# Two attention ramps rearranged: chunk subtractions to VectorE, other places for PE pieces, constants between quads, gathered rows in xn, sums on GpSimd

### What is the reference?

```python
x = x + L0_xattn(layernorm(x), ctx, mask)    # ALiBi slopes, masked softmax
x = x + L0_ffn(layernorm(x))                 # softmax router, each of 8 experts takes its top 256 rows
x = x + L1_xattn(layernorm(x), ctx)          # softmax of q k / sqrt(8)
x = x + L1_ffn(layernorm(x))                 # balanced assignment, 256 rows to each expert

def xattn(q, kv, ...):                       # both layers, without their scale, bias and mask
    wq, wk, wv = split(lin(q, wq_w, wq_b)), split(lin(kv, wk_w, wk_b)), split(lin(kv, wv_w, wv_b))
    attn = softmax(einsum('bhsd,bhtd->bhst', wq, wk))
    return lin(merge(einsum('bhst,bhtd->bhsd', attn, wv)), out_w, out_b)

def L0_ffn(xf):
    G, idx = top_k(softmax(xf @ router_w + router_b).T, 256)
    eo = relu(xf[idx] @ w1 + b1) @ w2 + b2
    return zeros.at[idx].add(eo * G)
```

### What was edited?

It touches five places: `rest` of chunks 4 to 7, 14 and 15 goes from GpSimd to VectorE, and `third` of chunk 12 and 13 to GpSimd; the pieces and the first values take other places between the heads; the constants' work on GpSimd is cut into eight pieces, one after each of the first eight quads, with the late loads issued from GpSimd; the gathered rows of layer 0 go into `xn` where they went into `ks`, and the rows of ones in `ks` are filled once, by VectorE, at the start; three of the four sums of the reloaded accumulators go to GpSimd.

```diff
-        gt = ks[:].rearrange("p a b -> p (a b)")[:, 0:4 * E * AUG].bitcast(F32).rearrange(
-            "p (c d) -> p c d", d=AUG)
+        gt = xn
...
             def first_keys(l):
-                sp.wait_ge(ones_ready, l + 1)
+                if l == 0:
+                    sp.wait_ge(ones_ready, 1)
...
             # sync, attention(l)
-                if l == 0:
-                    late_loads()
...
             # tensor
-            pe.wait_ge(bias_ready, 1)
-            first_values(1)
             def early_piece(k):
-                k == 1: turn_ctx(3)   2: keys(2, 7)    3: first_values(2)   5: turn_x(0, 2)
-                     6: queries(2, 13)   8: keys(3, 11)   9: first_values(3)   11: turn_x(0, 3)   13: queries(3, 16)
+                k == 0: pe.wait_ge(bias_ready, 1), first_values(1)
+                     2: turn_ctx(3)   3: keys(2, 7)    4: first_values(2)   6: turn_x(0, 2)
+                     7: queries(2, 13)   9: keys(3, 11)   10: first_values(3)  11: turn_x(0, 3)   13: queries(3, 16)
             def second_piece(k):
-                k == 1: turn_x(1, 2)   4: second_queries(2)   7: turn_x(1, 3)   10: second_queries(3)
+                k == 5: turn_x(1, 2)   7: second_queries(2)   9: turn_x(1, 3)   11: second_queries(3)
...
             # scalar: the two normed parts go ahead of the second chunk
             second(12)
+            norm_part(1, 2)
+            norm_part(1, 3)
             move_x(1)
             query_part(1)
             second(13)
-            norm_part(1, 2)
-            norm_part(1, 3)
...
             # vector
             def second_rows(c):
                 cols = slice(4 * c, 4 * c + 4)
-                ve.wait_ge(ld_x[c], 32)
-                ve.wait_ge(ld_ctx[c], 32)
-                link(ve.tensor_tensor(x[:, cols, :], x[:, cols, :], on[:, cols, :], ALU.add))
+                if c == 0:
+                    ve.wait_ge(ld_x[c], 32)
+                    ve.wait_ge(ld_ctx[c], 32)
+                    link(ve.tensor_tensor(x[:, cols, :], x[:, cols, :], on[:, cols, :], ALU.add))
+                else:
+                    ve.wait_ge(summed, c)
...
+            link(ve.memset(ks[64:96, :, :].bitcast(F32), TWO_ONES))
+            ve.sem_inc(ones_ready, 1)
             ve.wait_ge(pool_const, 2)
...
                         reduce_head(None, w, h)
-                        if l == 0 and h == 4 - 2 * w:
-                            first_values(2 + w)
+                        k = UH * w + h
+                        if l == 0:
+                            if k in (1, 5, 11):
+                                first_values(1 + (1, 5, 11).index(k))
+                            if k in (4, 8, 10, 14):
+                                rest(4 + (4, 8, 10, 14).index(k))
+                        elif k in (9, 13):
+                            rest(14 + (9, 13).index(k))
...
             ffn()
-            ve.wait_ge(y_ready, E)
-            link(ve.memset(ks[64:96, :, :].bitcast(F32), TWO_ONES))
-            ve.sem_inc(ones_ready, 1)
             second_rows(0)
             inverse_roots(0, 0, 4)
             norm_rows(x, xn, 0)
             second_rows(1)
             second_rows(2)
+            second_rows(3)
             rest(12)
-            second_rows(3)
-            third(12)
             inverse_roots(0, 4, NT)
...
             # gpsimd
+            def late_loads():      # the nine loads that were on sync, issued here after constants()
+            def constant_piece(q): # what followed the small loads in constants(), after quad q
+                0: clear acc_odd   1: load b2, late_b2   2: bias on x[0:8]   3: bias on x[8:16]
+                4 to 7: split late_b2, build b2_pick
...
                     for q in range(4 * b, 4 * b + 4):
                         normalise(it, q)
+                        if l == 0 and it is None and q < 8:
+                            constant_piece(q)
...
-                    add_to_residual(out_bias(1))
+                    add_to_residual(1, 0)
+                    add_to_residual(1, 1).then_inc(res_out, 1)
...
             write_image(gp, qimg[0], 0, 1)
-            third(2)
             gp.wait_ge(*image_done(1))
             for w in range(4):
                 load_queries(gp, 0, w // 2, w, first_q[w])
-            third(3)
-            write_image(gp, qimg[0], 1, 3)
-            for n in (4, 5):
-                rest(n)
-                third(n)
-            write_image(gp, qimg[0], 2, 5)
-            for n in (6, 7):
-                rest(n)
-                third(n)
-            write_image(gp, qimg[0], 3, 7)
+            third(2)
+            for c in (1, 2, 3):
+                third(2 * c + 1)
+                write_image(gp, qimg[0], c, 2 * c + 1)
+                if c < 3:
+                    third(2 * c + 2)
...
                 for c in (2 * e, 2 * e + 1):
                     scatter_add(dst, 0, c, done)
-            third(13)
-            for n in (14, 15):
-                rest(n)
+            for c in (1, 2, 3):
+                gp.wait_ge(ld_x[c], 32)
+                gp.wait_ge(ld_ctx[c], 32)
+                cols = slice(4 * c, 4 * c + 4)
+                gp.tensor_tensor(x[:, cols, :], x[:, cols, :], on[:, cols, :], ALU.add).then_inc(summed, 1)
+            for n in range(12, 16):
                 third(n)
```

More of the change, by code:

```diff
@@ L296, in build @@
         x_moved = sem("x_moved")
+        summed = sem("summed")
         out_full = sem("out_full")
@@ L405, in _ @@
                 load_rows(x, "x", c, ld_x)
[L407 to L413, removed]
             def written(chunks):
@@ L582, in _ @@
             mm.then_inc(ps_rv, 1)
-            pe.wait_ge(bias_ready, 1)
-            first_values(1)
             def early_piece(k):
-                if k == 1:
+                if k == 0:
+                    pe.wait_ge(bias_ready, 1)
+                    first_values(1)
+                if k == 2:
                     turn_ctx(3)
-                if k == 2:
+                if k == 3:
                     keys(2, 7)
-                if k == 3:
+                if k == 4:
                     first_values(2)
-                if k == 5:
+                if k == 6:
                     turn_x(0, 2)
-                if k == 6:
+                if k == 7:
                     queries(2, 13)
-                if k == 8:
+                if k == 9:
                     keys(3, 11)
-                if k == 9:
+                if k == 10:
                     first_values(3)
@@ L611, in second_piece @@
             def second_piece(k):
-                if k == 1:
+                if k == 5:
                     turn_x(1, 2)
-                if k == 4:
+                if k == 7:
                     second_queries(2)
-                if k == 7:
+                if k == 9:
                     turn_x(1, 3)
-                if k == 10:
+                if k == 11:
                     second_queries(3)
@@ L1954, in _ @@
                              ).then_inc(pool_const, 1)
-            gp.wait_ge(pool_const, 2)
-            link(gp.memset(ks[64:96, :, :].bitcast(F32), TWO_ONES))
-            gp.sem_inc(ones_ready, 1)
             link(gp.memset(vb[:], 0.0))
@@ L1977, in third @@
                                  ALU.subtract).then_inc(p3_ready, 1)
+            def late_loads():
+                for j in range(4):
+                    gp.dma_start(wst[:, 4 + j, :], a[names[1][j]]).then_inc(ld["late_w"], 16)
+                for col, j in ((2, 0), (3, 1), (0, 2)):
+                    gp.dma_start(bcol[:, col:col + 1], a[bnames[1][j]].unsqueeze(1)).then_inc(ld["biases"], 16)
+                for l in range(2):
+                    gp.dma_start(brow[:, 2 * l + 1, :], bcast(a[bnames[l][3]], P)).then_inc(ld["biases"], 16)
             def constants():
@@ L1988, in constants @@
                     gp.dma_start(dst, src).then_inc(ld["late"], 16)
+            def constant_piece(q):
                 clear = w2[:, 0:NT, :]
[L1990 to L2004, removed]
@@ L2005, in constants @@
-                for part in range(1, PARTS):
+                if q == 0:
+                    link(gp.memset(clear, 0.0))
+                    gp.dma_start(acc_odd.rearrange("(i p) d -> p i d", p=P), clear).then_inc(odd_clear, 16)
+                if q == 1:
+                    gp.dma_start(b2[:].rearrange("p e d -> p (e d)"),
+                                 bcast(a["L0_ffn_b2"].rearrange("e d -> (e d)"), E * D)).then_inc(ld["b2"], 16)
+                    link(gp.memset(late_b2[:], 0.0))
+                    for part in range(PARTS):
+                        gp.dma_start(late_b2[32 * part:32 * part + E, :], a["L1_ffn_b2"]).then_inc(ld["b2"], 16)
@@ new lines, in constant_piece @@
+                if q == 2:
+                    gp.wait_ge(ln_done, 2)
+                    gp.wait_ge(ln_act, 2)
+                    gp.wait_ge(ld["biases"], 16 * 5)
+                    add_to_residual(0, 0)
+                if q == 3:
+                    add_to_residual(0, 1).then_inc(res_out, 1)
```

(21 more changed lines are left out.)

### Where does the old version spend its time?

How to read it: one execution, slowest core, us unless ns; L and a number is a source line. 1 busy time by engine, 2 the same in 40 slices (tenths; PEclk the granted TensorE clock), 3 DMA queues, 4 the chain that set the end, 5 groups by cost and what they waited for, 6 DMA issues and landing times. The chain is left out here.

```text
span 662.5 us, 14683 instructions
## 1 busy us (share of the span) xinstructions
PE 509.5 (77%) x4837; PEld 353.5 (53%) x4843; DVE 427.5 (65%) x1906; ACT 275.8 (42%) x532; POOL 199.9 (30%) x278
## 2 busy tenths in 40 slices
PE   4789888999998666489244879779899844699882
PEld 3254555677776544479211445445556634567662
DVE  5746755888867566723335587667786769888710
ACT  2353644667675222134002336556677450122331
POOL 7335931211110022278700240221111000133573
PEclk9999977999999555679765779889899855598997
DMA  5342623433310311123562202443331040011131
GB/s 162 113 126 73 182 63 115 138 104 104 105 34 2 111 45 49 29 56 38 72 162 75 67 27 77 135 137 104 105 105 34 1 127 2 11 23 22 28 41 16
DMA packets 47174, 50.03 MB, mean 76 GB/s; under 512 B 7761, under 2 KB 39186, under 8 KB 47122
## 3 DMA queue, kind: packets, MB, share of 16 engines
q1 hardware_dynamic: 37234, 32.26, 16.9%
q0 software_dynamic: 9888, 17.11, 11.0%
HBM read 35.25 MB, written 13.70 MB: 74 GB/s over the span
## 5 line engine op out<-in xcount | busy, mean ns | idle before, releaser
L1541 DVE CUSTOM_DVE_ANT_0 xn<-ps,bias 128x256 f32<-128x256 f32 x256 | 96.0, 417 | 38.7 <-issue 37.4
L671 PE MATMUL ps<-ks,qs 72*128 72x256 bf16 x512 | 105.4, 291 | 16.3 <-DMA qs<-qimg 12.4
L687 PE MATMUL ps<-qs,ks 75*128 75x256 bf16 x512 | 105.1, 286 | 8.8 <-DMA qs<-m 8.5
L1546 DVE TENSOR_REDUCE mx<-ps 128x2 f32<-128x512 f32 x128 | 84.0, 677 | 35.5 <-PE ps L671 35.0
L1216 ACT ACTIVATE pbuf<-ps 128x512 f32<-128x512 f32 x128 | 69.5, 595 | 51.1 <-PE ps L691 51.1
L1220 ACT ACTIVATE pbuf<-ps 128x1024 f32<-128x1024 f32 x64 | 65.6, 1025 | 38.8 <-PE ps L687 38.4
L2048 POOL TENSOR_TENSOR on<-oq,rec 128x64 f32<-128x64 f32 (+1 forms) x64 | 18.7, 294 | 209.1 <-DVE rec L1577 209.0
L671 PEld LDWEIGHTS ps<-ks,qs 72*128 72x128 bf16 x512 | 45.2, 103 | 60.4 <-issue 17.2
L707 PE MATMUL ps<-pbuf,vb 128*32 128x256 f32 x1024 | 72.1, 401 | 1.5 <-DVE mr L1564 0.8
L687 PEld LDWEIGHTS ps<-qs,ks 75*128 75x128 bf16 x512 | 51.2, 102 | 24.1 <-DMA qs<-m 10.8
L691 PE MATMUL ps<-biasT,minus 128*128 128x256 bf16 x256 | 62.7, 280 | 0.0
(11 more groups left out here) (304 smaller groups left out, 1005.7 us busy)
## 6 DMA issues: line engine op xcount, KB each, us to landing
ks<-kimg SPq DMA_DIRECT2D x96, 96.0 KB
w<-in_L_ffn_w POOLq DMA_DIRECT2D x32, 256.0 KB, 4.5
qs<-qimg SPq DMA_DIRECT2D x28, 288.0 KB
kimg<-parts SPq DMA_DIRECT2D x16, 192.0 KB, 2.7
qimg<-parts POOLq DMA_DIRECT2D x8, 192.0 KB, 3.3
qs<-m SPq DMA_DIRECT2D x96, 4.0 KB, 2.0
qimg<-parts SPq DMA_DIRECT2D x8, 192.0 KB, 2.7
qs<-qimg POOLq DMA_DIRECT2D x4, 288.0 KB, 8.1
```

What stands on the lines that cost most here:

```text
L671: mm = pe.matmul(o, qs[0:PAIRS, slot // 2, c0 + st * P:c0 + st * P + P], ks[0:PAIRS, slot // 2, c0:c0 + S], start=True, stop=True)
L687: mm = pe.matmul(o, ks[0:ROWS, slot // 2, h * S + tt * P:h * S + tt * P + P], qs[0:ROWS, slot // 2, h * S:h * S + S], start=True, stop=l == 1)
L1541: ins = ve.tensor_tensor_reduce(flat_xn[:, (h % 2 * 2 + st) * S:(h % 2 * 2 + st + 1) * S], ps[:, h % 2, st * S:st * S + S], bias[:, st, :] ...
L1546: ins = ve.tensor_reduce(mx[:, w % 2, 2 * h:2 * h + 2], ps[:, h % 2, :].rearrange("p (a b) -> p a b", a=2), AX.X, ALU.max)
```

### What were the times without the change?

| | |
|---|---|
| median of 3 runs | 665.55 us (662.34 to 666.08) |
| the profiled execution's own time | 664.07 us |
| its span | 662.5 us |
| PE busy | 509.5 us (77%) |
| DVE busy | 427.5 us (65%) |
| ACT busy | 275.8 us (42%) |
| POOL busy | 199.9 us (30%) |
| TensorE's granted clock, mean | 0.826 of full speed |

### What was predicted before the run?

The prediction took the ramp before each layer's attention loop as what holds the kernel and the change acts on: 5.5 + 1 + 2.5 + 4 + 1 - 2 = 12 us, from 665.55 to 653.5 us, range 646 to 661.

### Did it help?

New time over old: 0.9688, so faster.

The changed kernel takes 643.99 us (median of 4 runs, 641.66 to 645.29) where the kernel before takes 664.73 (median of 4, 662.34 to 666.08): ratio 0.9688, 95% interval 0.9646 to 0.9730, so 20.7 us or 3.1% faster. A few executions of a kernel fall into a slower state, and every ratio in this document leaves those out, so it need not be the quotient of two medians. The profiled execution's own time is 641.66 us beside its span of 640.0; the mean granted clock is 0.827, as before (0.826).

What follows compares the result with a forecast made beforehand.

Steps and rivals of the forecast that it cites:

- The reload: Second ramp, after layer 0's FFN: keys load during the FFN, so the accumulator reload follows the last scatter; 5.5 us saved.
- A shorter VectorE chain behind the sums: Second ramp: sums moved to POOL shorten VectorE's chain to the later normed rows; about 1 us saved.
- Heads that no longer wait for ScalarE's rows: Second ramp: PE pieces move later, so the second head no longer waits 2.63 us for ScalarE's normed rows; 2.5 us saved.
- The stack loads behind the first ramp: First ramp: late loads leave the queue and large constants follow the first quads, against PE's 5.85 us stack wait; 4 us saved.
- the earlier first loads: First ramp: the first query loads go out earlier; about 1 us saved.
- Given back: Both ramps: POOL's sums and split additions stretch other VectorE operations, and chunk subtractions stop VectorE between heads; 2 us lost.
- The strongest way to the other side: Both ramps: VectorE, waiting for ScalarE's chunks, holds 32 heads by 0.6 us each; 19 us lost, time 672; slower 0.05.

### Why the prediction missed: a collision that went, and waits that cost more than their idle time

The main cause of the 20.7 us is threefold, and each part was shown alone: the waits for stacks behind the first ramp (with the constants in pieces and the late loads on GpSimd, and nothing else, 8.4 us), the collision of a VectorE subtraction with GpSimd's bias addition in the second ramp (with only the addition moved out of the way, 4.9 us; 6.1 in the trace), and the reload held back by key loads (with only the gathered rows in xn, 4.9 us). They make 18.2 of the 20.7 us, each with an interval of about 4 us either way. The rest was not tried alone: it is read from the trace.

The forecast was 653.5 us, range 646 to 661, from a sum of 12 us; the changed kernel took 643.99. The direction was right. Two terms were wrong in the main: a collision was entered as a cost that stays, and it went, for 6.0 us; and the loads behind the first ramp were priced at 4 us and gave 7.5. Point by point:

- **The reload, 5.5 us forecast.** Right in size: 5.02 us from the last scatter to the first sum. The forecast put it all down to the key loads that stood ahead of the reload in SyncE's queue. The earlier issue gave 2.0 us of it; the other 3.0 came after the issue, where the reload landed sooner with the key loads out of the way.
- **A shorter VectorE chain behind the sums, 1 us.** Wrong in sign: the stretch from the first sum to the first head lost 1.46 us. GpSimd's sums and a last piece held three small VectorE operations for 1.17 to 1.27 us each where they take 0.16 or 0.17, 3.1 us in all, more than the 2.8 us of work that VectorE was spared; with the rest of the chain that lost 0.5 us. Of the other 1.0 us, 0.9 went because ScalarE now makes eight normed rows ahead of the second chunk's turned rows, a price that the forecast put at nothing.
- **Heads that no longer wait for ScalarE's rows, 2.5 us.** About right, by the trace alone: 3.26 us from the first head to the second maximum. The wait of 2.63 us is gone, but only 1.2 of the 3.26 is less idle time of PE. About 2.0 is PE's own busy time, since the granted clock was near a half for 11.1 us before (0.51) and for 4.2 us after (0.50). With the 0.9 us of the point above taken off, the new order on ScalarE and PE gave about 2.4.
- **The stack loads behind the first ramp, 4 us, and the earlier first loads, 1 us.** The mechanism was right and the size was off: 7.5 us behind the third quad, and 1.6 up to it, which no run has alone. The forecast took 4 of the one idle wait of 5.85 us. The gap between the third and fourth output quad fell from 12.35 to 4.18 us, so that wait cost 8.2: behind it PE's matmuls ran on at a granted clock of 0.67 for 6.6 us. Both the place in the queue and the 1.5 MB of constants beside the loads counted: with the late loads alone issued sooner the gap was 9.70, with the constants alone in pieces 5.40, with both changed 4.17 us. With the late loads alone the wait for the stack went, but PE waited 3.71 us for the small load of the negated maxima, and the kernel was no faster (664.03 us). The gain is not whole either: a wait of 3.05 us is left, and its step takes 9.14 us where 4 is undisturbed.
- **Given back, 2 us.** This step failed. The forecast read the VectorE subtraction that lasts 4.49 us beside GpSimd's 4.50 us addition of a bias, took it as a cost that stays, and expected more such. More came, the three of the second point. But the one it had read went, and it was the largest gain of the second ramp. The subtraction fell to 0.40 us and 6.0 us went with it: 4.1 of stretched time, and the rest because PE, idle for 3.58 us before, no longer worked the next 7.3 us at a granted clock of 0.50.

Why the collision went was not argued in the forecast at all: that it went was luck, and it isn't the splitting of the addition. With the last chunk subtraction on VectorE, GpSimd's last piece, and the addition behind it, follow from a place in VectorE's own stream; in the changed kernel the last VectorE subtraction starts 0.24 us ahead of the addition. With that chunk subtraction placed one head sooner in the changed kernel, the addition starts first: its two halves hold VectorE for 2.25 and 2.33 us, the trace loses 5.9 us again, and the kernel takes 651.41 us. The gain rests on a margin of a quarter of a us.

The Trainium skill, page "SBUF — State Buffer", section "SBUF: two separate sides", says that VectorE and GpSimd share a pair of ports as an exclusive lock, held for a whole instruction by the one that starts first; on VectorE's side it names operations with two inputs in SBUF, as this subtraction has, and those in a two-port mode. The traces agree in both directions: 4.49 us for the subtraction that came 0.15 us after the 4.50 us addition, 0.40 us for the one that came 0.24 us ahead. The maxima read from PSUM beside the same addition were not stretched (eight of them in 4.98 us, 0.62 each, where the mean of all is 0.68).

The Trainium skill, page "TensorE: Matmul & The Clock Gate", section "HAM oscillation — how this bites in real kernels", says that waits between bursts of matmuls put the engine back to its lower clock, so that the next burst pays too. The traces agree: 0.50 over the 7.3 us behind the collision, and 1.00 over the same steps with the addition moved away.

The strongest way to the other side that the forecast named, VectorE's chunk subtractions holding every head, didn't come about: the maxima of the second ramp took 3.26 us less, and those of the first were done 1.6 us sooner.

### What carries over to other kernels?

Price a wait of PE by the gap it leaves between two marks of the work, set against an undisturbed gap of the same kind, and not by its idle time alone: 5.85 us of idle time cost 8.2 here; the collision that left PE idle for 3.58 us cost 6.0. When an operation on VectorE lasts just as long as one on GpSimd beside it, ask first whether the change moves the two against each other; such a cost can go whole, and it can come back by moving one line by one head. Loads that are not needed yet are worth taking out of a queue that carries the next stack or reload, and large ones also out of the time in which that stack lands; the first without the second gave nothing here (664.03 us, ratio 0.9995).

### What was not expected of the hardware?

Cutting GpSimd's addition in two halves did not let VectorE in for good: with the last chunk subtraction one head sooner, where the addition starts first, the first half held a cast for 2.25 us and the second the next subtraction for 2.33, as long as the undivided addition had held one subtraction (4.49 us). And two short waits had the price of a long one: in the kernel before, PE was busy for 0.38 us between 104.30 and 107.20 us, in two waits of 1.17 and 1.47 us, and then ran at a granted clock of 0.54 for 7.30 us; the quads at 104.29 and 114.45 are 10.16 us apart, where 4 is undisturbed:

```profile
104.30:107.20 2.90, 0.38 (x2) 0.13 (x2) 0.89 (x6) 0.37 (x1) 0.29 (x1) 0.99 0.30 101
107.20:114.50 7.30, 7.26 (x43) 4.50 (x44) 3.04 (x19) 2.58 (x6) 0.00 (x0) 0.54 0.15 54
```
